# Second scores and attended sums by pairs of query tiles

## What was changed

The order of the blocks becomes: for two neighbouring query tiles, each key tile, each head, and then the one or two query tiles that need it. `strips` walks over the blocks and joins two neighbours with the same head and key tile, within half a chunk. Both `scores` and `times_v` then issue one product of 256 columns for such a pair. The last key tile of a pair of query tiles is needed by one of them alone and keeps 128 columns. A unit (four heads, half of the queries) has the same number of blocks and ends in the same chunk.

```diff
-    BLOCKS = [(g * HG + h, q, k) for g, half in UNITS for q in range(half * NT // NH, (half + 1) * NT // NH)
-              for k in range(q + 1) for h in range(HG)]
+    BLOCKS = [(g * HG + h, q, k) for g, half in UNITS for first in range(half * NT // NH, (half + 1) * NT // NH, 2)
+              for k in range(first + 2) for h in range(HG) for q in range(max(first, k), first + 2)]
+
+    def strips(start, end):
+
+        n = start
+        while n < end:
+            h, q, k = BLOCKS[n]
+            tiles = 2 if n + 1 < end and BLOCKS[n + 1] == (h, q + 1, k) else 1
+            yield n, tiles
+            n += tiles
...
-                for n in range(part_of * PER_CHUNK // 2, (part_of + 1) * PER_CHUNK // 2):
-                    h, q, k = BLOCKS[PER_CHUNK * g + n]
-                    o = PS[:, 2 * (g % 2) + n // 4, (n % 4) * P:(n % 4 + 1) * P]
-                    last = mm(o, k_st[0:NEAR, h, k * P:(k + 1) * P], q_st[0:NEAR, h, q * P:(q + 1) * P],
-                              start=True, stop=k < q)
+                first = PER_CHUNK * g + part_of * PER_CHUNK // 2
+                for n, tiles in strips(first, first + PER_CHUNK // 2):
+                    h, q, k = BLOCKS[n]
+                    bank, at = 2 * (g % 2) + n % PER_CHUNK // 4, n % 4 * P
+                    last = mm(PS[:, bank, at:at + tiles * P], k_st[0:NEAR, h, k * P:(k + 1) * P],
+                              q_st[0:NEAR, h, q * P:(q + tiles) * P], start=True, stop=k < q)
                     if k == q:
-                        last = mm(o, identb[:, :], mask_kq[:, :], start=False, stop=True)
+                        last = mm(PS[:, bank, at:at + P], identb[:, :], mask_kq[:, :], start=False, stop=True)
...
-                for n in range(start, start + PER_CHUNK // 2):
+                for n, tiles in strips(start, start + PER_CHUNK // 2):
...
-                    last = mm(PS[r:r + 32, 4, (q % 4) * P:(q % 4 + 1) * P], v_flat[:, v:v + 32],
-                              pT[(n // PER_CHUNK) % P_RING][:, (n % PER_CHUNK) * P:(n % PER_CHUNK + 1) * P],
-                              start=(k == 0), stop=(k == q), tile_position=(0, r))
+                    last = mm(PS[r:r + 32, 4, (q % 4) * P:(q % 4 + tiles) * P], v_flat[:, v:v + 32],
+                              pT[(n // PER_CHUNK) % P_RING][:, (n % PER_CHUNK) * P:(n % PER_CHUNK + tiles) * P],
+                              start=(k == 0), stop=(k == q + tiles - 1), tile_position=(0, r))
```

## What the kernel has to compute

```python
q_lat = (x @ Wq_down).reshape(b, t, H, L)      # k_lat, v_lat alike
...
q = jnp.concatenate([q_c, _apply_rope(q_e, cos, sin)], axis=-1)
k = jnp.concatenate([k_c, _apply_rope(k_e, cos, sin)], axis=-1)
scores = jnp.einsum('bhqd,bhkd->bhqk', q, k) * scale
causal = jnp.tril(jnp.ones((t, t), dtype=bool))
scores = jnp.where(causal[None, None], scores, -jnp.inf)
att = jax.nn.softmax(scores, axis=-1)
y = jnp.einsum('bhqk,bhkd->bhqd', att, v)
y = y.transpose(0, 2, 1, 3).reshape(b, t, c)
return y @ Wc
```

## Baseline

| | us |
|---|---|
| time, median of 3 runs (614.09 to 622.24) | 619.73 |
| span of the profiled execution, slowest core | 614.5 |
| TensorE matmuls busy in it | 504.1 (82%) |
| VectorE busy | 427.4 (70%) |
| ScalarE busy | 286.4 (47%) |
| GpSimd busy | 296.7 (48%) |
| second scores, L1561, 576 products | 55.9 |
| attended sums, L1592, 1152 records | 51.7 |
| causal masks of the second scores, L1564 | 18.2 |

### One profiled run, no edit

The page is one execution under the profiler, slowest core; times in us unless marked ns, Lnnn a source line. Parts: engine busy times, 40 slices in busy tenths (PEclk is TensorE's granted clock), DMA queues, the critical chain, the costliest instruction groups (busy, mean ns, idle before and its releaser), DMA issues.

```text
span 614.5 us, 9389 instructions; the slowest of 8 cores (606.4 to 614.5 us)
## 1 busy us (share of the span) xinstructions
PE 504.1 (82%) x3736; PEld 328.4 (53%) x3736; DVE 427.4 (70%) x701; ACT 286.4 (47%) x363; POOL 296.7 (48%) x212
## 2 busy tenths in 40 slices
PE   2999798999899998979989576556666665889997
PEld 2857665555557775654434254344444444575486
DVE  4267397989796235578576899999999999363011
ACT  1223023344336767645543655665566655445300
POOL 1000414999994001001004799999999998203000
PEclk9989599999899999998995858999888888899999
DMA  8964775200000000000001110010110000000001
GB/s 219 231 221 137 227 193 168 61 4 1 4 1 4 2 2 3 1 2 0 3 0 50 54 70 35 35 69 34 35 68 35 35 35 0 1 2 0 0 22 47
DMA packets 19889, 32.45 MB, mean 53 GB/s; under 512 B 4259, under 2 KB 12963, under 8 KB 19843
## 3 DMA queue, kind: packets, MB, share of 16 engines
q1 hardware_dynamic: 18614, 30.73, 16.9%
q10 hardware_dynamic: 1232, 1.12, 0.5%
HBM read 24.25 MB, written 1.21 MB: 41 GB/s over the span
## 4 chain that ended last, share of the span: by engine, by line
PE 52%; DVE 29%; issue 11%; ACT 3%; DMA 3%; SPq 2%; DVEq 0%; ACTq 0%
DVE arena L1344 8%; DVE arena L1332 6%; DVE slots L1180 6%; PE PS L1592 5%; PE PS L1548 5%; PE PS L1849 4%; PE PS L1839 4%; PE PS L1561 4%; PE PS L1455 3%; PE PS L1799 3%; PE PS L1405 3%; PE PS L1824 2%; DVE cos L1344 2%; PE PS L1777 2%; DMA arena<-in_WqT 2%
## 5 line engine op out<-in xcount | busy, mean ns | idle before, releaser
L752 POOL TENSOR_TENSOR arena<-arena 128x1024 f32<-128x1024 f32 x64 | 149.8, 2369 | 53.9 <-DMA arena<-b_d 48.3
L1799 PE MATMUL PS<-ident,arena 128*128 128x128 f32 x448 | 78.8, 308 | 67.1 <-DVE arena L1332 58.1
L1344 DVE TENSOR_TENSOR_SCAN arena<-PS,arena 128x1024 f32<-128x1024 f32 x56 | 127.1, 2276 | 3.1 <-ACT PS L958 3.1
L1799 PEld LDWEIGHTS PS<-ident,arena 128*128 128x128 f32 x448 | 58.3, 158 | 104.4 <-DVE arena L1332 44.8
L931 ACT ACTIVATE arena<-PS 128x1024 f32<-128x1024 f32 x72 | 73.6, 1024 | 71.0 <-PE PS L1561 54.3
L1180 DVE TENSOR_REDUCE slots<-PS 128x1 f32<-128x512 f32 (+3 forms) x152 | 93.0, 657 | 19.4 <-PE PS L1551 17.6
L958 ACT ACTIVATE PS<-arena,a_neg 128x1024 f32<-128x1024 f32 x64 | 71.4, 1115 | 8.9 <-DVE arena L1344 7.5
L1548 PE MATMUL PS<-arena 96*128 96x512 bf16 (+3 forms) x192 | 58.9, 344 | 7.8 <-DMA arena<-arena 2.9
L1561 PE MATMUL PS<-arena 99*128 99x128 bf16 x576 | 55.9, 221 | 0.0
L1592 PE MATMUL PS<-arena 128*32 128x128 f32 x1152 | 51.7, 282 | 0.0
L1332 DVE SCALAR_TENSOR_TENSOR arena<-PS,c_t,arena 128x512 f32<-128x512 f32 x64 | 46.4, 725 | 3.8 <-PE PS L1799 3.8
(11 more groups left out here) (228 smaller groups left out, 924.3 us busy)
## 6 DMA issues: line engine op xcount, KB each, us to landing
arena<-b_d SPq DMA_DIRECT2D x16, 512.0 KB, 3.3
arena<-arena SPq DMA_DIRECT2D x22, 192.0 KB
arena<-arena SPq DMA_DIRECT2D x22, 64.0 KB
z_first<-in_x SPq DMA_DIRECT2D x2, 512.0 KB, 6.9
arena<-in_WqT SPq DMA_DIRECT2D x1, 1024.0 KB, 12.1
arena<-in_WkT SPq DMA_DIRECT2D x1, 1024.0 KB, 15.5
w_in<-in_WvT SPq DMA_DIRECT2D x1, 1024.0 KB, 18.2
X<-in_L_ffn_W_expT SPq DMA_DIRECT2D x1, 1024.0 KB, 10.4
```

Of the source, the lines that this page charges most:

```text
L752: u_ready.step(pool.tensor_tensor(u_r[n % URING], dtx[:, d], bb[(s + 1) % 2], ALU.mult))
L1344: h_ready.step(V.tensor_tensor_scan(h_r[n % HRING], a_psum[n % 2], u_r[n % URING], 0.0, ALU.mult, ALU.add))
L1799: last = tr(PS[:, TURN_BANKS[n % len(TURN_BANKS)], d * P:(d + 1) * P], h_r[(s * DTL + d) % HRING][:, i * P:(i + 1) * P], ident[:, :])
```

## On the chip

The kernel now needs 1.9% more time.

The changed kernel takes 630.96 us (median of 4 runs, 628.18 to 633.99) against 619.36 us for the kernel before, timed beside it: a ratio of 1.0192 with a 95% interval of 1.015 to 1.0233. It is slower by 11.6 us, above the forecast range of 610 to 625. In some executions, whatever the kernel, the cores of one die or both have a lower granted clock and the time is some per cent longer; the ratios and stage lengths in this document leave such executions and cores out, while a median over all executions is called so.

A forecast was written before the change was run, and what follows sets the result against it. TensorE was taken to set the pace from 185 to 227 us, with VectorE also nearly full from 95 to 185 us. Savings of 1 + 1.4 = 2.4 us, counted as 2 us, gave 617.7 us, likeliest range 610 to 625 us.

The forecast's parts named there:

- paired scores: Second scores: 256 of 576 products removed, same columns streamed; pairing saves perhaps 3 ns each, 256 x 3 = 1 us.
- the price of the attended sums: Attended sums: 0.21 us for four products beyond a fixed 0.15 us; stays if columns, partly returns if paid per record.
- a tenth of 14 us: Attended sums: share of the per-record cost counted as saved by having fewer records, 1.4 us.
- 0.21 x 64: Attended sums: 0.21 us for four products, times 64, given as 14 us, of which some returns if paid per record.
- counter-case: Half chunks between row-maximum products: two heads, not four, may take 0.36 + 0.21 us; 12 us, to 632 us; over 2% slower 0.05.
- about 60 halves: Halves standing apart between row-maximum products, counted for the slower case; two bands there would give 12 us.
- the 2% that had a chance of 90%: Whole kernel: a time within 2% of the kernel before, chance 0.90; over 2% faster or slower, 0.05 each.
- the chunks and the ends of units stay: Whole attention: masks, exponentials, chunks and ends of units stay; chunk counts and their order against other work are unchanged.
- Which work sets the pace: TensorE between 185 and 227 us, busy 41.90 of 42.00 us; VectorE and TensorE both nearly full from 95 to 185 us.

## Review

### Why the prediction was wrong

- **Main cause.** The change gathers two heads in most half chunks of the attended sums (four blocks, the products of `times_v`), where all four heads stood before. A head writes one band of 32 partitions, and bands work side by side; with two in use a half takes 0.56 us and not 0.36. Where first-score products (for the row maxima) separate the halves, as in 42 of them, this can't be made up. The kernel before, with only its halves dealt out so that each holds two heads and nothing else changed, has the stretch with the row maxima longer by 10.4 us (94.2 against 83.8, at like granted clocks) with 48 such separated halves; the change, with 42, made it longer by 10.8 us (94.6), and the kernel slower by 11.6 us (630.96 against 619.36). With the new order and the paired scores kept and 24 of the halves dealt out over four bands again, the stretch fell by 4.6 us, 0.19 us for each (93.7 to 89.1, both with most sums narrowed to 128 columns).
- **The step that failed** is the price of the attended sums. The prediction counted a tenth of 14 us as gain, for records saved (its 0.21 x 64 is 13.4), and took the columns of a half to cost what they did, four heads side by side, though the half now holds two. In place of 1.4 us less, the busy time of the sums rose by 10.6 us (51.7 to 62.3). It named the true mechanism as its counter-case, with two bands costing 0.36 + 0.21 us and 632 us as the time, and gave slower by over 2% a chance of 5%. The rows before the change already carried it: 0.21 us for four products on four bands could be columns running side by side, and then two heads take twice that. The doubt should have gone into the sum. Of about 60 halves it assumed, 42 are separated and of this kind. That the ratio, 1.0192 (1.015 to 1.0233), still lies within the 2% that had a chance of 90% is luck: the forecast was 2 us faster.
- **Records saved bring nothing.** The sums of a chunk (eight blocks) with nothing between them take 0.57 us as 16 records of 128 columns or 8 of 256, and a half with two heads' blocks 0.57 us as 8 records or 0.56 us as 4. With the sums narrowed to 128 columns again behind the first key tile and the halves left as they lay, the kernel took 629.38 us, 1.0176 times the kernel before. None of the 14 us came back in any of these.
- **The paired scores** were priced rightly in size: two products of 256 columns take 0.22 us where four of 128 took 0.23. Their busy time fell by 1.4 us (55.9 to 54.5), which disappears in the rest.
- **That "the chunks and the ends of units stay"** was true of their number but missed their make-up. The odd key tile shifts the pairs, so that 16 of the 72 chunks hold three blocks on one band. Such a chunk takes 0.77 us in one piece and not 0.57. The stretch behind the row maxima grew from 71.6 to 73.8 us with 9 of them, which by the difference are worth 1.8 us. All kernels with the new order show 73.8 to 74.2 us there, the kernels with the old one 71.6 to 72.0.
- **Which work sets the pace** was read rightly: TensorE stayed nearly full (28.40 of 30 us between 120 and 150), its 12.0 us of extra busy time lie beside a kernel slower by 11.6, and the row maxima only came later.
- The Trainium skill, "TensorEngine Tiling (Array Packing)", section "Key Properties", says that different tiles of the array can execute weight loads and matmuls in parallel, and that a change of tiling mode drains TensorE. The trace agrees with the first: two blocks on each of four bands take the same 0.57 us as two on each of two. The fixed 0.15 us of every piece is compatible with the second; no run here separates the drain from other causes of it.
- **Left open.** In the stretch with the row maxima 42 x 0.20 us and one contiguous chunk of the 0.77 us kind give 8.6 of the 10.8 us (9.1 by the 0.22 us a half that the kernel before showed with two heads to a half); the remaining 2.2 us may be waits between the two engines and wasn't isolated. Behind the attention the changed kernel is 1.9 us longer in the profiled executions, the others between 0.8 us shorter and 1.9 longer; no cause is claimed.

### What to carry to other kernels

Where small products share the array by bands, count the blocks on the fullest band of each *contiguous* piece, not instructions or columns in total: a wider instruction that fills fewer bands is a loss as soon as other work separates the pieces. If pairing is wanted, either deal the pieces out so that every band has an equal share (that alone took 4.6 us off the stretch for 24 halves), or put the pieces together and check what had been waiting for the work between them (the changed kernel so edited had the stretch at 89.4 us for 94.6, and not at the 84 hoped for). When a counter-case has an exact price from rows and nothing in the profile speaks against it, give it the weight in the chances that it earns.

### What was not expected of the hardware

- Fewer instructions bought nothing here: halving the records of a four-band piece (16 to 8) left its length at 0.57 us.
- On four bands the order of issue didn't matter: blocks of one head back to back, two records of 256 columns in a row on the same band, still ended in 0.57 us with the other bands' work.
- In the kernel before, with the two halves of each chunk's sums put together, the sums were busy 5.0 us less and the kernel gained nothing (ratio 1.0008). The sums had spaced the row-maximum products for VectorE: from 95 to 200 us, TensorE's matmuls waited 5.3 us for banks that VectorE empties, for 1.6 before, and its weight loads 17.1 us for 12.5.
